# A graph-attention kernel: the exponent shift of a tile on GpSimd instead of VectorE

## The edit

The two one-column operations move to GpSimd's queue, in the form of `tensor_scalar`; VectorE's scores no longer have `below` ahead of them or `shift` behind. GpSimd handles the eight tiles of each stage in a loop placed ahead of the norm operations of that stage's end.

```diff
-    def vector_shift(self, dve, t):
-
+    def gpsimd_shift(self, pool, t):
+
+        pool.wait_ge(self.y_max, t + 1)
+        pool.wait_ge(self.H_made, t // 2 + 1)
+        one = slice(t, t + 1)
+        pool.tensor_scalar(self.below[:, one], self.u[:, one], -4.0 * SLOPE, self.H[:, t, STEEP_S1:STEEP_S1 + 1],
+                           ALU.mult, ALU.add).then_inc(self.below_made, 1)
+        pool.wait_ge(self.below_made, t + 1)
+        pool.tensor_scalar(self.shift[:, one], self.u[:, one], -4.0, self.below[:, one], ALU.mult,
+                           ALU.min).then_inc(self.shift_made, 1)
+
+    def vector_scores(self, dve, t):
         dve.wait_ge(self.y_max, t + 1)
         dve.wait_ge(self.H_made, t // 2 + 1)
-        one = slice(t, t + 1)
-        dve.scalar_tensor_tensor(out=self.below[:, one], in0=self.u[:, one], scalar=-4.0 * SLOPE,
-                                 in1=self.H[:, t, STEEP_S1:STEEP_S1 + 1], op0=ALU.mult,
-                                 op1=ALU.add).then_inc(self.below_made, 1)
-
-    def vector_scores(self, dve, t):
-        one = slice(t, t + 1)
         if t >= 2:
             dve.wait_ge(self.pr_made, t - 1)
         dve.scalar_tensor_tensor(out=self.m["t"][:, t % 2, :], in0=self.s2row[:],
                                  scalar=self.H[:, t, MINUS_S1:MINUS_S1 + 1], in1=self.m["y"][:, t % 2, :],
                                  op0=ALU.max, op1=ALU.add).then_inc(self.t_made, 1)
-        dve.wait_ge(self.below_made, t + 1)
-        dve.scalar_tensor_tensor(out=self.shift[:, one], in0=self.u[:, one], scalar=-4.0, in1=self.below[:, one],
-                                 op0=ALU.mult, op1=ALU.min).then_inc(self.shift_made, 1)
...
             self.vector_max(dve, t)
-            self.vector_shift(dve, t)
             self.vector_scores(dve, t)
...
             pool.memset(fc.H[:, :, W2 + 2:W2 + 3], 1.0).then_inc(w["ones_made"], 1)
+            for t in range(NT):
+                gat1.gpsimd_shift(pool, t)
             for t in range(0, NT, 2):
                 norm2.gpsimd_rstd(pool, w["minus_half"], t, t + 2)
+            for t in range(NT):
+                gat2.gpsimd_shift(pool, t)
             for t in range(0, NT, 2):
                 norm3.gpsimd_rstd(pool, w["minus_half"], t, t + 2)
             fc.gpsimd_G(pool)
+            for t in range(NT):
+                hand.gpsimd_shift(pool, t)
             pool.wait_ge(hand.t_made, NT)
```

## The computation

```python
h = relu(layernorm(x))
Wh = h @ W                                  # 1024 x 128
e = leaky_relu(Wh @ a1 + (Wh @ a2).T, 0.2)  # 1024 x 1024
e = where(adj > 0, e, -inf)
out = softmax(e, axis=-1) @ Wh              # layer 1: elu(out); layer 3: elu, residual, relu
x = x + out
```

## Where the time went without the edit

| | |
|---|---|
| median of 3 runs | 254.12 us (253.85 to 255.51) |
| profiled execution, span of its slowest core | 252.6 us (cores 249.2 to 252.6) |
| TensorE matmul busy | 224.4 us, 89% |
| VectorE busy | 189.5 us, 75%, 483 instructions |
| ScalarE busy | 163.0 us, 64% |
| GpSimd busy | 24.2 us, 10%, 58 instructions |
| chain that ended last | TensorE 51%, VectorE 19%, ScalarE 15% |
| `below`, 24 operations | 2.6 + 1.3 us busy |
| `shift`, 24 operations | 2.4 + 1.2 us busy |

### Profiler output for the unedited kernel

One profiled execution on the slowest core, in us unless ns is written; L12 is line 12 of the kernel. 1 busy time (PEld: TensorE's weight loads), 2 busy tenths in 40 slices (PEclk: granted clock), 3 DMA queues, 4 the chain that ended last, 5 costly groups with the idle time before them and its releaser, 6 DMA issues.

```text
span 252.6 us, 4740 instructions; the slowest of 8 cores (249.2 to 252.6 us)
## 1 busy us (share of the span) xinstructions
PE 224.4 (89%) x1710; PEld 171.1 (68%) x1710; DVE 189.5 (75%) x483; ACT 163.0 (64%) x295; POOL 24.2 (10%) x58
## 2 busy tenths in 40 slices
PE   6779989989799878789986899989999999689991
PEld 6533423445364667689974799967888888469990
DVE  2699688999999785899984999820785424399965
ACT  2258599678887755499954798753412423559993
POOL 1510600000001032000130000310000000000041
PEclk9999799999999997999999999999999999999999
DMA  6998343000054100000000000000000000000002
GB/s 119 261 316 233 93 166 131 38 4 3 0 166 107 63 3 0 0 3 0 3 0 4 0 3 0 4 0 1 0 3 0 0 3 0 0 0 4 0 3 83
DMA packets 4759, 11.46 MB, mean 45 GB/s; under 512 B 384, under 2 KB 2432, under 8 KB 4608
## 3 DMA queue, kind: packets, MB, share of 16 engines
q1 hardware_dynamic: 4736, 11.16, 15.4%
HBM read 10.63 MB, written 0.52 MB: 44 GB/s over the span
## 4 chain that ended last, share of the span: by engine, by line
PE 51%; DVE 19%; ACT 15%; issue 11%; DMA 2%; POOL 1%; DVEq 0%; ACTq 0%; POOLq 0%; SPq 0%
PE psum L876 7%; PE psum L547 6%; PE psum L568 5%; PE psum L1194 4%; DVE gat_y L286 4%; PE psum L1222 3%; PE psum L1217 3%; ACT att_wt L1279 3%; DVE clip_high L757 3%; PE psum L559 3%; PE psum L246 3%; PE psum L524 3%; DVE att_wt L1391 2%; PE psum L679 2%; ACT gat_pr L432 2%
## 5 line engine op out<-in xcount | busy, mean ns | idle before, releaser
L1391 DVE SCALAR_TENSOR_TENSOR att_wt<-att_wt,clip_high 128x1024 f32<-128x1024 f32 x32 | 37.7, 1220 | 5.5 <-ACT att_wt L1279 5.5
L1279 ACT ACTIVATE att_wt<-psum,bounds 128x1024 f32<-128x1024 f32 x32 | 34.0, 1114 | 6.4 <-PE psum L1194 6.4
L876 PE MATMUL psum<-fc_H,clip_high 128*128 128x257 f32 x128 | 28.8, 380 | 0.0
L876 PEld LDWEIGHTS psum<-fc_H,clip_high 128*128 128x128 f32 x128 | 24.1, 190 | 3.3
L286 DVE CUSTOM_DVE_ANT_0 gat_y<-gat_s2row,nbias 128x1024 f32<-128x1024 f32 x16 | 19.3, 1209 | 6.3 <-ACT gat_s2row L267 6.3
L432 ACT ACTIVATE gat_pr<-gat_t,gat_shift 128x1024 f32<-128x1024 f32 x16 | 18.4, 1149 | 6.3 <-DVE gat_shift L306 6.2
L302 DVE SCALAR_TENSOR_TENSOR gat_t<-gat_s2row,gat_H,gat_y 128x1024 f32<-128x1024 f32 x16 | 20.4, 1278 | 0.0
L1194 PE MATMUL psum<-att_qT,att_kT 32*128 32x256 f32 (+1 forms) x192 | 18.3, 480 | 2.3 <-ACT att_wt L1279 2.2
L524 PE MATMUL psum<-ident,gat_pr 128*128 128x128 f32 x128 | 16.8, 274 | 1.9 <-ACT gat_pr L432 1.9
L137 POOL TENSOR_TENSOR ln_rstd<-ln_var_eps,minus_half 128x2 f32<-128x2 f32 (+1 forms) x13 | 10.3, 789 | 85.3 <-DVE ln_var_eps L124 85.3
L1217 PE MATMUL psum<-att_wt,att_vn 128*32 128x256 f32 (+1 forms) x192 | 17.9, 477 | 0.0
(11 more groups left out here) (176 smaller groups left out, 438.3 us busy)
## 6 DMA issues: line engine op xcount, KB each, us to landing
adj<-in_adjT SPq DMA_DIRECT2D x8, 512.0 KB, 7.8
adj<-in_adj SPq DMA_DIRECT2D x8, 512.0 KB, 3.4
later<-in_later SPq DMA_DIRECT2D x1, 1421.5 KB, 14.1
x<-in_x SPq DMA_DIRECT2D x2, 256.0 KB, 4.3
out_x<-x SPq DMA_DIRECT2D x4, 128.0 KB, 1.8
first<-in_first SPq DMA_DIRECT2D x1, 257.0 KB, 6.4
```

The source lines that it names most:

```text
L876: last = pe.matmul(self.acc(t), self.prT[:, j, t * P:(t + 1) * P], self.H[:, j, 2:W2 + 3], start=(j == 0), stop=(j == NT - 1))
L1279: act.activation(self.wt[:, u % WT_RING, 2 * p:2 * p + 2, :], self.scores[:, 2 * p:2 * p + 2, :], ACT.Exp, bias=self.w["minus_clip"][:], s ...
L1391: dve.scalar_tensor_tensor(out=wt, in0=wt, scalar=LOWEST_WEIGHT, in1=high, op0=ALU.max, op1=ALU.min).then_inc(self.wt_made, 1)
```

## A guess before measuring

Three engines were taken to run at nearly the same pace, with TensorE's 2.66 us a tile holding it after each stage's filling. 254.1 - 0.75 (filling) - 0.3 (hidden waits) = 253.1 us, range 251.9 to 254.4.

## Timing with the edit

Change in run time: +4.0%.

The changed kernel takes 264.17 us (median of 4 runs, 263.41 to 266.20) against 254.17 us: a ratio of 1.040, 95% interval 1.035 to 1.045. The profiled execution itself took 266.20 us, the longest of the four; its slowest core spans 264.3 us, the others 259.8 to 261.6.

What follows compares the result with a forecast made beforehand.

Steps and rivals of the forecast that it cites:

- VectorE gains 0.15 us a tile: Around VectorE's scores: without the two operations, scores start about 0.08 us sooner and the exponential comes about 0.07 us sooner.
- GpSimd's pair fits under the scores: GpSimd's chain beneath VectorE's scores: the shift is there near 103.8, against scores that end at 104.5.
- The one of 1,277 ns among the nine: One of nine small GpSimd operations in the earlier profile, cited for GpSimd being slow beside VectorE's long operations.
- The filling of a stage: Two tiles through VectorE: 0.30 us gained in the first and last stage, 0.15 us in the second, 0.75 us together.
- TensorE's 2.66 us hold the pace after: After filling, TensorE's transposes and weighing set the tile pace; hidden waits there give 0.3 us for all 24 tiles.
- The way to a slower kernel: GpSimd's pair slow beside VectorE: shift 1.3 us later, once in each of three stages; 258 us; chance 0.07.

Runs made afterwards that it cites:

- the spare pair: Kernel before, its two operations still on VectorE, with the same pair also made on GpSimd into columns nobody reads: 254.07 us, ratio 1.0007.

## Afterwards

### Why the prediction was wrong: GpSimd's operations were held under VectorE's scores

The change made the kernel 10.0 us slower, 264.2 us against 254.2. The main cause, shown: VectorE's scores and its row maximum each read two tensors in SBUF, and a one-column operation that GpSimd starts while one of them runs does not end before it does. GpSimd's operations took 1.1 us on average (53.3 us for 48), and up to 2.4 us, where the same operations take 0.27 and 0.29 us with VectorE standing still. `shift` came late by that, and the exponential waits for it. When the scores of the first stage alone read one of their inputs from PSUM (zeros in place of the maximum's output, so without mask and slope), GpSimd's operations took 0.26 to 0.31 us under them, and that stage went from 39.14 us back to 34.43 us on the slowest core, against 34.79 us before the change; on the other seven it went from 37.9 to 38.0 us back to 34.5 to 34.9 us.

This is what the Trainium skill says in "SBUF — State Buffer", section "Who interferes with whom": a VectorE instruction with two SBUF inputs contends with a GpSimd instruction that reads SBUF, and not one with at most one SBUF input outside the two-port modes. The traces agree: operations held for over 1 us end 0.05 to 0.2 us behind the end of a VectorE operation. The same page, section "A bandwidth-pool intuition that's wrong (but worth ruling out)", has about 115 ns behind VectorE's end for another case, GpSimd's writing of DMA descriptors blocked by a VectorE copy.

Point by point:

- VectorE gains 0.15 us a tile. Nearly right. With GpSimd unhindered, by scores that read PSUM, the first exponential followed the first maximum by 1.44 us in place of 1.64 us, and the maxima were 2.52 us apart on VectorE in place of 2.66.
- GpSimd's pair fits under the scores, at 188 ns an operation and 0.1 us a hand-over, so that the shift is ready 0.6 us after the maximum. This is the step that failed. It was ready 107.98 - 104.01 = 3.97 us after the first one. Without the hold the step would have stood: with scores that read PSUM the shift was ready 105.58 - 104.78 = 0.80 us after the maximum, 0.5 us before the scores' end. The 188 ns is what the six operations made from 30.1 us on took, when VectorE stood idle. The one of 1,277 ns among the nine was named in the prediction, as the way to a slower kernel, but not laid beside what VectorE ran. In the trace before it starts at 27.72 us and ends at 29.00, and a VectorE operation with two SBUF inputs runs until 28.94:

```profile
26.58 2.36 DVE L1391 SCALAR_TENSOR_TENSOR att_wt<-att_wt,clip_high 128x1024 f32<-128x1024 f32 x2 [0.68 <-ACT att_wt L1279]
```
```profile
27.72 2.21 POOL L1608 TENSOR_SCALAR later<-att_setup 128x1 f32<-128x1 f32 x3 [14.39 <-ACT att_setup L1313]
```

The two engines read different tensors there, so the hold needs no shared tensor. The next of the nine took 626 ns and ended at 29.60, behind another VectorE operation with two SBUF inputs that ended at 29.55.

- The filling of a stage gains 0.15 to 0.30 us, TensorE's 2.66 us hold the pace after. This held as far as it was tested: with GpSimd unhindered in the first stage alone, that stage gained 34.79 - 34.43 = 0.36 us on the slowest core. On the other seven it ran from 0.27 us gained to 0.06 us lost, so of the gain itself the runs show no more than that it is small.
- The way to a slower kernel was named: slow small operations beside VectorE's long ones, 1.3 us late once a stage, 258 us, at a chance of 0.07. The mechanism was right. Two sizes were missed. In the first tile of each stage the first operation stayed out through the scores and the next maximum as well, 2.39 to 2.40 us, so the first exponential came 2.5 us later, not 1.3: 3 x 2.5 = 7.5 us. And what follows was not free. In the first stage TensorE waited 2.88 us and then ran at half clock. From its first transposes of exponentials to the end of tile 1's it took 114.75 - 109.36 = 5.39 us in place of 109.76 - 106.07 = 3.69 us. That is the slowest core; the other seven lost 1.1 us less in this stage. In the last stage GpSimd, held twice a tile, set the pace at 244.63 - 241.84 = 2.79 us in that tile, where 2.66 was the pace before.

From the first maximum to the last exponential the three stages took 24.14, 24.15 and 23.08 us in place of 20.22, 20.55 and 20.21 on the slowest cores: 10.4 us more together, beside 10.0 us between the medians and 11.7 us between the two profiled spans. Of these 11.7 us, 0.8 lie ahead of the first maximum, where nothing was changed.

VectorE was not slowed. With the pair made on GpSimd as well, but the exponential still fed by VectorE, the kernel took 254.07 us beside 254.04, and GpSimd's operations were held too, 1.2 us on average. Nor is GpSimd slow at such an operation after a wait: with VectorE's scores made to wait until GpSimd was done, all 48 took 0.27 to 0.33 us, though the kernel took 272.38 us (one run), since VectorE then stood still in every tile. With only the second of the two operations on GpSimd it took 258.72 us.

Left open: what lets GpSimd in between scores and maximum in some tiles and not in others. The traces narrow it. With the maximum right behind the scores and nothing between, GpSimd stayed out through both (six of six, three in the changed kernel and three with only `shift` on GpSimd). With only `shift` on GpSimd and a reciprocal of VectorE right behind the scores, without a pause, it stayed out four times and got in three times; where VectorE came a few hundredths of a us or more late to the reciprocal, it always got in. That VectorE starts an operation before the one ahead has ended is not enough by itself: with the spare pair VectorE did so too, but had its own `shift` between, and none of the 48 operations took over 1.34 us. Open too is how much of the cost is the clock, which also fell in the later stages (0.66 from 148 to 152 us, 0.79 from 232 to 240 us on the slowest core). The cores bound it in the last stage: on one whose granted clock stayed at 1.00 from 226 to 250 us it took 34.7 us from the first maximum to the end in place of 31.8, and on the four whose clock fell to about 0.5 it took 36.0. So 2.9 us came without the clock, and up to 1.3 us more may be the clock's.

### What to carry to other kernels

Before small work is moved from VectorE to GpSimd, look at what VectorE runs at that moment: under an operation with two SBUF inputs a GpSimd operation that reads SBUF costs the rest of that operation, and perhaps the next, whatever its size. Such work belongs where VectorE waits or reads one of its two inputs from PSUM, or where nobody waits for it. That a VectorE operation with a single input in SBUF leaves GpSimd alone was not shown here: in the trace before, a GpSimd operation took 376 ns in place of 188 beside one, and ended 0.06 us behind it. An outlier among durations in a trace should be laid beside the other engines' operations before it is called one.

### What the runs showed of the hardware

- A one-column GpSimd operation took 264 to 269 ns or 286 to 329 ns with VectorE idle, and 1.1 to 2.4 us when started under VectorE operations with two SBUF inputs of 1.2 to 1.3 us each. Under a VectorE operation of the same 1.28 us with one input in PSUM it took 0.26 to 0.31 us.
- The custom row maximum (two SBUF inputs) holds GpSimd as the scores do: `shift` took a median of 1,191 ns under it when the pair was made beside the unchanged VectorE work.
- The hold was one-sided here: VectorE's 24 scores took 1,277 to 1,278 ns on average with GpSimd held beneath them, as before. The 1,285 ns of the changed kernel are no sign of a hold, as they were 1,284 to 1,285 ns too where the scores waited until GpSimd was done.
- After a TensorE wait of 2.88 us the granted clock stood at 0.50 (1.2 GHz) from 110 to 114 us and was back at 1.00 from 116 us on the slowest core. The seven others were back at 1.00 by 112 us, and that stage took 37.9 to 38.0 us on them, 39.14 us on the slowest.
